# Early tiles' best experts in five parts, and four stores of gate rows spread over the attention algebra

### What is the reference?

```python
h = _layernorm(x) * (1 + ca) + sa
x = x + ga * attention(h)               # no softmax: products of q, k and v, group norm per head
h = _layernorm(x) * (1 + cb) + sb
gate_hidden = einsum('nh,erh->ner', h, W_A)
scores = sqrt(sum(gate_hidden * gate_hidden, axis=-1))     # 8 scores of each token
topk_scores, topk_idx = top_k(scores, 2)
w = softmax(topk_scores)
y_e = (silu(W_B[e] @ gate_hidden[e]) * (W_up[e] @ h)) @ W_down[e]
x = x + gb * sum over the best two e of w_e * y_e
```

### What does the change do?

ScalarE waits for gb (`gb_in`) before the first of the split groups instead of after the last, and issues the four stores at four places among the splits and copies instead of in two pairs. VectorE's search for the best and second-best expert of the first 24 tiles, two blocks of six and five operations after the second and fourth step of the drain, becomes five parts of two, two, two, four and one operation after the second to the sixth step.

```diff
+            act.wait_ge(gb_in, 16)
+            gate_rows(0)
             splits(0)
             keep_a(0)
             keep_a(1)
+            gate_rows(1)
             splits(1)
             keep_a(2)
             columns(0)
             splits(2)
+            gate_rows(2)
             keep_a(3)
             splits(3)
-            act.wait_ge(gb_in, 16)
-            for b in range(2):
-                gate_rows(b)
             deviations(0)
+            gate_rows(3)
             columns(1)
-            for b in range(2, BATCH):
-                gate_rows(b)
             deviations(1)
...
-            def best(c, first, last):
+            def best(c, first, last, parts=(0, 1, 2)):
...
+                if 0 in parts:
+                    (largest score; where it is)
+                if 1 in parts:
+                    (times the experts' codes; largest code)
+                if 2 in parts:
+                    (one-hot of that code; for c == 0 also the scores without it)
...
-            token_steps(dve, second_pass, 6, 1, {TILES + 1: best_early, TILES + 3: second_early})
+            def best_early(c, *parts):
+                def step():
+                    if c == 0 and 0 in parts:
+                        dve.wait_ge(scores_done, 1)
+                    best(c, 0, EARLY, parts)
+                return step
+
+            token_steps(dve, second_pass, 6, 1, {TILES + 1: best_early(0, 0), TILES + 2: best_early(0, 1),
+                                                 TILES + 3: best_early(0, 2), TILES + 4: best_early(1, 0, 1),
+                                                 TILES + 5: best_early(1, 2)})
```

More of the change, by code:

```diff
@@ L1241, in best @@
                 codes = code[:].unsqueeze(1).to_broadcast(shape)
[L1242 to L1255, removed]
@@ L1257, in second_early @@
-            def second_early():
-                best(1, 0, EARLY)
-            token_steps(dve, second_pass, 6, 1, {TILES + 1: best_early, TILES + 3: second_early})
+                if 0 in parts:
+                    then(dve.tensor_reduce(top[:, c, first:last], of, AX_X, ALU.max), top_done)
+                    then(dve.tensor_tensor(coded[:, first:last, :], of,
+                                           top[:, c, first:last].unsqueeze(2).to_broadcast(shape), ALU.is_equal), top_done)
+                if 1 in parts:
+                    then(dve.tensor_tensor(coded[:, first:last, :], coded[:, first:last, :], codes, ALU.mult), top_done)
+                    then(dve.tensor_reduce(first_code[:, c, first:last], coded[:, first:last, :], AX_X, ALU.max), top_done)
@@ new lines, in best @@
+                if 2 in parts:
+                    then(dve.tensor_tensor(pick[:, c, first:last, :], codes,
+                                           first_code[:, c, first:last].unsqueeze(2).to_broadcast(shape), ALU.is_equal),
+                         top_done)
+                    if c == 0:
+                        then(dve.scalar_tensor_tensor(out=rest[:, first:last, :], in0=pick[:, 0, first:last, :],
+                                                      scalar=-FAR, in1=of, op0=ALU.mult, op1=ALU.add), top_done)
```

### What does the profiler show before the change?

How to read it: one execution, slowest core, us unless ns; L and a number is a source line. 1 busy time by engine, 2 the same in 40 slices (tenths; PEclk the granted TensorE clock), 3 DMA queues, 4 the chain that set the end, 5 groups by cost and what they waited for, 6 DMA issues and landing times.

```text
span 560.7 us, 12539 instructions
## 1 busy us (share of the span) xinstructions
PE 505.0 (90%) x3351; PEld 451.4 (81%) x3351; DVE 374.0 (67%) x1006; ACT 274.5 (49%) x651; POOL 293.0 (52%) x315
## 2 busy tenths in 40 slices
PE   3989998789999961789999999999999999999992
PEld 3765697557777741569999999999999999999981
DVE  4574756569999987826666666666666666666661
ACT  5684333247777731024554554554555555545540
POOL 1016512187777705425566656665565665656642
PEclk9899999989999986589999999999999999999998
DMA  8870657766566510023455545555455455455432
GB/s 249 258 226 16 189 163 205 241 180 192 184 193 187 169 56 7 5 78 75 88 107 94 94 98 96 92 100 97 89 103 96 89 103 95 90 104 94 89 49 28
DMA packets 55197, 66.84 MB, mean 119 GB/s; under 512 B 10380, under 2 KB 49296, under 8 KB 55128
## 3 DMA queue, kind: packets, MB, share of 16 engines
q0 software_dynamic: 16528, 29.82, 27.6%
q1 hardware_dynamic: 33784, 31.61, 18.8%
q10 hardware_dynamic: 4832, 4.72, 2.8%
HBM read 44.08 MB, written 22.17 MB: 118 GB/s over the span
## 4 chain that ended last, share of the span: by engine, by line
PE 58%; DMA 16%; DVE 12%; issue 7%; POOL 3%; ACT 2%; POOLq 1%; SPq 1%; DVEq 0%; ACTq 0%
DMA out<-y,dest 13%; PE ps L872 10%; PE ps L874 10%; PE ps L873 10%; PE ps L700 8%; PE ps L891 3%; PE ps L961 2%; PE ps L962 2%; PE ps L737 2%; POOL out L1554 2%; PE ps L832 2%; PE ps L765 1%; DMA x_more<-in_x 1%; PE ps L938 1%; DVE hd_lo L1194 1%
## 5 line engine op out<-in xcount | busy, mean ns | idle before, releaser
L1554 POOL DMA_INDIRECT out<-y,dest x71 | 112.7, 1587 | 47.4 <-DMA out<-y,dest 23.8
L1541 POOL DMA_INDIRECT rows<-h_rows,token x71 | 70.4, 992 | 94.2 <-ACT gate L676 83.6
L872 PE MATMUL ps<-wg_hi,h_hi 128*128 x284 | 89.6, 315 | 1.1 <-DVE h_lo L1347 1.1
L872 PE MATMUL ps<-wd_hi,act_hi 128*128 x284 | 85.6, 301 | 1.6 <-DVE act_lo L1363 1.5
L874 PE MATMUL ps<-wg_hi,h_lo 128*128 x284 | 83.7, 295 | 0.0
L873 PE MATMUL ps<-wg_lo,h_hi 128*128 x284 | 83.6, 294 | 0.0
L873 PE MATMUL ps<-wd_lo,act_hi 128*128 x284 | 79.6, 280 | 0.0
L874 PE MATMUL ps<-wd_hi,act_lo 128*128 x284 | 79.6, 280 | 0.0
L665 ACT ACTIVATE silu<-ps 128x512 f32<-128x512 f32 x71 | 42.4, 598 | 61.8 <-PE ps L962 61.8
L683 ACT ACTIVATE gt<-ps 128x128 fp32r<-128x128 f32 x71 | 19.7, 278 | 82.7 <-PE ps L700 82.7
L1363 DVE TENSOR_TENSOR act_lo<-ps,act_hi 128x512 fp32r<-128x512 f32 x71 | 49.1, 692 | 14.3 <-ACT act_hi L688 14.3
(11 more groups left out here) (238 smaller groups left out, 1214.3 us busy)
## 6 DMA issues: line engine op xcount, KB each, us to landing
stage_g<-in_wg SPq DMA_DIRECT2D x32, 208.0 KB, 3.4
xbuf<-in_x SPq DMA_DIRECT2D x48, 128.0 KB, 2.7
h_rows<-gb_bc ACTq DMA_DIRECT2D x4, 1024.0 KB, 12.3
out<-x2buf SPq DMA_DIRECT2D x32, 128.0 KB, 1.9
h_rows<-h SPq DMA_DIRECT2D x32, 128.0 KB, 2.2
stage_d<-in_wd SPq DMA_DIRECT2D x30, 128.0 KB, 2.4
x_more<-in_x SPq DMA_DIRECT2D x16, 128.0 KB, 3.7
rows<-h_rows,token POOLq DMA_INDIRECT x71, 3.4
```

Source lines behind the costliest of these rows:

```text
L872: pe.matmul(out_, hi, w_hi, start=first, stop=False)
L1541: pool.indirect_dma_start(rows[:, s % ROWBUFS, :], None, h2_dram, bass.IndirectOffsetOnAxis(ap=token[:, s:s + 1], axis=0))\
L1554: pool.indirect_dma_start(out, bass.IndirectOffsetOnAxis(ap=dest[:, s:s + 1], axis=0), y[:, s % YBUFS, :], None, compute_op=ALU.add).then_ ...
```

### What were the times without the change?

| what | value |
|---|---|
| time, median of 3 executions | 568.59 us (565.69 to 569.18) |
| profiled execution, its time | 562.49 us |
| profiled execution, its span | 560.7 us |
| mean granted clock of TensorE | 0.96 |
| busy: TensorE, VectorE, GpSimd, ScalarE | 505.0, 374.0, 293.0, 274.5 us |
| 56 to 80 us: TensorE busy, DMA share | 24.00 of 24.00 us, 0.64 |
| 80 to 90 us: TensorE busy, DMA share | 8.94 of 10.00 us, 0.37 |
| 90 to 102 us: TensorE busy, DMA share | 11.42 of 12.00 us, 0.99 |
| 102 to 115 us: TensorE busy, DMA share | 8.54 of 13.00 us, 0.74 |
| 200 to 225 us: TensorE busy, granted clock | 8.20 of 25.00 us, 0.73 |
| 225 to 561 us: TensorE busy, granted clock | 317.96 of 336.00 us, 0.97 |

### Faster or slower?

Slower: a run takes 1.2% more time than it did.

The changed kernel is slower: median 573.04 us over 21 executions (567.38 to 581.33), against 565.01 us for the kernel before over 21 executions (561.62 to 569.18), taken in turn. The ratio is 1.0118, with a 95% interval of 1.0093 to 1.0144, or about 6.7 us of 565. The ratio leaves out executions more than 1.5% above the fastest of their own kernel (six of the changed kernel's 21 and none of the other's), which is why it is smaller than the ratio of the two medians, 1.0142.

A forecast was written before the change was run, and what follows sets the result against it. The prediction took the algebra and the drain as chains through TensorE, VectorE and ScalarE. A 3.5 us delay less 2 us from the drain made about 1.5 us slower, 570.1 us, range 565.0 to 574.5.

The forecast's parts named there:

- The delay itself: Attention algebra: ScalarE waits for gb until about 74.2 us, so TensorE's moments begin at about 78.3 us, 3.5 us late.
- the case that it called strongest against it: Early stores crowd the last weight chunks' loads and the new gap lowers TensorE's clock: 4 to 6 us more, near 575 us.
- The clock: Attention algebra: the new gap lowers TensorE's clock; with the stores' crowding of loads, 4 to 6 us more.
- The traffic: Attention algebra: early stores crowd the loads of the last weight chunks; with the lower clock, 4 to 6 us more.
- The gain in the drain: Drain of the second pass: spreading VectorE's search operations saves 1.7 us, perhaps 2 if TensorE's clock falls less.
- A wait of 3.09 us: Drain: TensorE's wait for a low part; two VectorE operations stand ahead of it instead of six, 1.6 us saved.
- one of 1.28 us: Drain: the next such wait of TensorE, with five more VectorE operations ahead of it; about 1.1 us saved.
- The stores gain nothing by being early: Early stores gain nothing on the path, for no wait on them was seen.

### Why was the prediction right in its direction and short in its size?

The forecast was 570.1 us with a range of 565.0 to 574.5, slower by 1.5 us. The time, 573.04 us, lies in the range and the kernel is slower, but by about 6.7 us (ratio 1.0118), a little over 1%, to which the forecast gave one chance in ten. That the time itself came so near is in part luck: the forecast started from the median of three executions, 568.59 us, and over 21 executions the kernel before takes 565.01 us, so the start was 3.6 us too high and the loss 5.2 us too small.

**The main cause.** ScalarE works in order. The wait for gb, put ahead of its splits of the weight chunks, holds back its own copies of the first products, and through the splits VectorE's copies as well; TensorE's next products, the moments, need both. ScalarE was idle for 8.91 us, nearly all of it for the transfer, and TensorE 3.46 us for VectorE's copies. With the wait and the first store put just behind ScalarE's two copies, and all else as changed, the kernel took 562.96 us, 0.9962 of the kernel before (0.9927 to 0.9997). So this place is worth about 8.8 us, more than the net loss of 6.7, although the store was issued at nearly the same time in both.

**The delay itself was forecast well.** The forecast had gb landing at 74.2 us and the moments at 78.3 us, 3.5 us late. They began at 78.62 us, 3.8 us late.

**What failed is the sum's pricing of that delay at its own length.** The forecast added 3.5 us for the delay, took off 2 us for the drain, and left two further costs to the case that it called strongest against it, with 4 to 6 us. Both came.
- The clock: behind the gap TensorE ran at a granted clock of 0.50, its lower level of 1.2 GHz, from 80 to 90 us, although it was busy for all 10.00 us. The stage with the moments took 15.4 us instead of 8.7 in the profiled execution. With twelve unused matmuls filling the gap that stage ran at full clock in 9.2 us; the time was lower by 2.3 us, which the intervals do not tell from nothing. That the clock was lower is not a matter of one execution: the median of the mean granted clock was 0.953 over the 21 executions of the changed kernel and 0.9625 over ten with the drain's half alone. The Trainium skill, "TensorE: Matmul & The Clock Gate", section "What's actually happening", says that the clock is throttled by default and that activity releases it. The trace agrees in that the clock fell behind an idle stretch and that filling the stretch kept it up; how soon the release came differed here, for the low clock lasted about 13 us in the change and about 3 us in the kernel with only the third store moved, whose program is the same up to there.
- The traffic: the third store, issued just before the last weight chunks are asked for, made ScalarE wait 3.81 us for one of them, and a stage of 6.6 us became 9.3 us. With that store alone moved behind the last chunks the stage took 7.0 us and the kernel 566.76 us, 1.0023 of before. This cost leans on the first: with the wait and the first store moved and the third store left in place, only 0.0012 separated the kernel from the one with the new drain alone, less than the intervals can tell from nothing.

**The gain in the drain was forecast well in its order, and short by the clock.** Forecast were 1.7 us, perhaps 2 with a better clock. The drain is 2.8 us shorter, 9.7 us instead of 12.5; with the drain's half of the change alone the kernel took 561.05 us, 0.995 of before (0.991 to 0.999). A wait of 3.09 us became 1.52 (1.6 us forecast), one of 1.28 us became 0.30, and the step between them grew one of 0.94. In another kernel the old drain ran at full clock, and measured from the first operation of the search it took 11.4 us, against 12.2 us at the clock of 0.86 and 9.5 us for the new one. So the new order gained 1.9 us, near the 1.7, and the clock 0.8 us in this pair of executions.

**"The stores gain nothing by being early"** held: no kernel with early stores was faster than the one with the new drain and the old stores.

Put together, the drain's half makes the kernel 0.995 of before, and the stores' half turns that into 1.0118, about 9.5 us. By the ratios about 3.5 us of these come with the wait alone (1.0062, with old stores and old drain), under 1 us with the early stores while the wait and the first store stand later, and some 5 us only when the early wait and the early stores are together; each figure is known to some 2 or 3 us. What stays open is how those 5 us divide between low clock and late chunks. Moving the third store gives back 5.4 us; moving the first two gives 2.4 us and filling the gap 2.3 us, neither clear of noise, and these overlap. The clock's part in the wait's own loss is open too: with the wait alone the mean granted clock was no lower than before (0.9605 and 0.959 in the medians), although it fell behind the gap in the profiled execution.

### What carries over to other kernels?

On an engine that works in order, a wait stands for everything behind it: ask when the awaited transfer lands, and put the wait after the work that others need before then. A gap on TensorE can cost more than its length where its clock falls behind it, so price both. And a large store issued just before small loads that a chain awaits can be paid for by the chain, even when the DMA engines are half idle on average: here it was so behind the early wait, and not with that wait and the first store later.

### What did the runs show of the hardware?

The time that the low clock lasts behind the same gap was not the same from one execution to another: 15.4 us for the second stage in one trace and 10.5 us in another, with the same instructions on every engine up to its end. It is also seen in the spread of the changed kernel: its executions of 567.4 us had a mean granted clock of 0.963, and the one of 581.33 us had 0.939. Nor did the length of a gap tell what followed. In the algebra gaps of 1.75, 2.37 and 2.66 us in three kernels were followed by a clock of 0.61, 1.00 and 0.64, and in the old drain, which has the same program in two of the kernels, the clock was 0.86 around a gap of 3.09 us in one and 1.00 around one of 3.10 us in the other.
